# Matmuls with unread results added to TensorE's attention stage

## What was changed

A new function issues matmuls of the 128x128 identity with 512 columns of resident weights, into a bank whose content is not needed. It is called with 40 matmuls before the loop of steps, with two ahead of each half of the row transposes at steps 3 and 7, and with two in each half of the steps 11 to 16. In the late steps the first half also waits for the last projection's result to have been read.

```diff
+            def stay_warm(products, bank):
+
+                for n in range(products):
+                    pe.matmul(banks[:, bank, :], id_r[:], wh[:, 0:S], start=True, stop=True)
+
             def x_turn(b, half):
...
                 if step % 4 == 3 and step + 5 < NG:
                     a_side_free(step, half)
+                    if step > 0:
+                        stay_warm(2, 6)
                     x_turn((step + 5) // 4, half)
+                if step > NG - 6:
+                    if half == 0:
+                        a_side_left(NG - 6)
+                    stay_warm(2, 6)
                 if step % 2 == 0 and step + 4 < NG:
...
+            stay_warm(40, 1)
             for step in STEPS:
                 if step == -2:
                     a_side(step, 0)
```

## The program it belongs to

```python
x = x + 0.5 * ffn(layernorm(x))     # 8 experts, best 2 per row, 2 shared
x = x + attention(layernorm(x))
x = x + 0.5 * ffn(layernorm(x))

kqv = x @ Wqkv + bqkv               # k, q, v: 16 heads of 16
scores = einsum('bsnh,btnh->bnst', k, q) / 4
scores = triu(scores) + -10000.0 * tril(ones, k=-1)
attn = softmax(scores, axis=2)
out = einsum('bnkq,bknh->bqnh', attn, v) @ Wo + bo
```

## Baseline

| | |
|---|---|
| median of three timed runs | 629.33 us (626.75 to 635.09) |
| profiled execution, its own time | 626.05 us |
| span of its trace | 624.3 us |
| TensorE (PE) busy | 513.0 us, 82% |
| VectorE (DVE) busy | 420.4 us, 67% |
| ScalarE (ACT) busy | 267.6 us, 43% |
| chain that ended last: PE, DVE, DMA | 65%, 20%, 6% |

### One profiled run, no edit

One profiled execution on the slowest core, in us unless ns is written; L12 is line 12 of the kernel. 1 busy time (PEld: TensorE's weight loads), 2 busy tenths in 40 slices (PEclk: granted clock), 3 DMA queues, 4 the chain that ended last, 5 costly groups with the idle time before them and its releaser, 6 DMA issues.

```text
span 624.3 us, 11335 instructions
## 1 busy us (share of the span) xinstructions
PE 513.0 (82%) x4034; PEld 426.8 (68%) x4034; DVE 420.4 (67%) x838; ACT 267.6 (43%) x437; POOL 252.3 (40%) x331
## 2 busy tenths in 40 slices
PE   1699999999953558988999998877799999999930
PEld 1388899999942435655656665545498989999920
DVE  5769776565557896655787776815679775565538
ACT  4633453333333216455555555654642543333320
POOL 0400477766451643434343222330100577776430
PEclk9999999999985776887999999988899999999975
DMA  6610474323117763472452753002310563222139
GB/s 248 202 48 35 158 227 136 102 91 91 73 66 269 101 103 49 58 104 45 61 82 39 89 71 36 3 3 80 135 30 13 156 192 106 106 100 93 60 133 321
DMA packets 37215, 64.20 MB, mean 103 GB/s; under 512 B 5740, under 2 KB 23212, under 8 KB 37164
## 3 DMA queue, kind: packets, MB, share of 16 engines
q1 hardware_dynamic: 23388, 36.75, 26.7%
q0 software_dynamic: 7488, 20.46, 9.9%
q10 hardware_dynamic: 6288, 6.29, 2.9%
HBM read 34.02 MB, written 16.52 MB: 81 GB/s over the span
## 4 chain that ended last, share of the span: by engine, by line
PE 65%; DVE 20%; DMA 6%; ACT 4%; issue 4%; SPq 1%; POOL 0%; DVEq 0%; POOLq 0%; ACTq 0%
PE banks L367 15%; PE banks L369 13%; PE banks L368 13%; PE banks L949 6%; DVE smax L1275 5%; PE banks L930 3%; PE banks L1170 3%; PE banks L1152 3%; DVE x L1441 2%; PE banks L899 2%; DMA stage<-w_exp 2%; DVE x L1435 2%; PE banks L1097 1%; PE banks L1037 1%; DVE stats L1403 1%
## 5 line engine op out<-in xcount | busy, mean ns | idle before, releaser
L1275 DVE TENSOR_REDUCE smax<-banks 128x2 f32<-128x1024 f32 (+2 forms) x80 | 96.2, 1217 | 29.6 <-PE banks L913 29.4
L552 POOL DMA_INDIRECT xn<-normal_x,source x64 | 65.3, 1020 | 109.1 <-DVE goal L1595 90.2
L576 POOL DMA_INDIRECT token_y<-ys,goal x78 | 76.1, 976 | 49.2 <-DVE ys L1688 34.8
L634 ACT ACTIVATE prob<-banks 128x1024 f32<-128x1024 f32 x80 | 80.1, 1026 | 30.8 <-PE banks L930 30.7
L496 POOL TENSOR_SCALAR_AFFINE_SELECT prob<-prob 128x256 f32<-128x256 f32 x96 | 36.7, 407 | 74.0 <-ACT prob L634 73.2
L367 PE MATMUL banks<-eh,exh 128*128 x156 | 54.0, 346 | 0.0
L369 PE MATMUL banks<-eh,exl 128*128 x156 | 50.6, 325 | 0.0
L930 PE MATMUL banks<-qst,kst 50*128 50x512 f32 (+3 forms) x256 | 40.5, 377 | 12.2 <-DVE smax L1275 11.1
L368 PE MATMUL banks<-el,exh 128*128 x156 | 50.4, 323 | 0.0
L725 ACT ACTIVATE ehh<-banks 128x512 fp32r<-128x512 f32 x40 | 23.9, 598 | 57.3 <-PE banks L1170 57.3
L367 PE MATMUL banks<-eh,ehh 128*128 x156 | 44.4, 284 | 4.1 <-DVE ehl L1681 4.1
(11 more groups left out here) (197 smaller groups left out, 1380.6 us busy)
## 6 DMA issues: line engine op xcount, KB each, us to landing
stage<-w_exp SPq DMA_DIRECT2D x16, 608.0 KB, 4.1
normal_x<-xn ACTq DMA_DIRECT2D x4, 1024.0 KB, 5.0
qst<-hiT SPq DMA_DIRECT2D x32, 128.0 KB, 3.8
kst<-hiT SPq DMA_DIRECT2D x32, 128.0 KB, 5.9
eh<-token_y SPq DMA_DIRECT2D x8, 512.0 KB, 7.6
x<-x_in SPq DMA_DIRECT2D x4, 512.0 KB, 5.2
qst<-loT SPq DMA_DIRECT2D x16, 128.0 KB, 5.0
kst<-loT SPq DMA_DIRECT2D x16, 128.0 KB, 6.4
```

Of the source, the lines that this page charges most:

```text
L552: pool.indirect_dma_start(out=xs[p % RING][:, c, :], out_offset=None, in_=normal_x[f], in_offset=bass.IndirectOffsetOnAxis(ap=source[:, 2 ...
L576: pool.indirect_dma_start(out=token_y, out_offset=bass.IndirectOffsetOnAxis(ap=goal[:, 2 * p + c:2 * p + c + 1], axis=0), in_=ys[p % 2][:, ...
L634: nc.scalar.activation(prob_all[:, (ROW_UNITS * g + u) % NPR, :, :], pair_of("score", g, u), ACT.Exp, scale=HD ** -0.5).then_inc(s["p"], 1)
L1275: nc.vector.tensor_reduce(dst, o, X, ALU.max).then_inc(s["mx"], 1)
```

## A guess before measuring

In the attention TensorE works strictly in order, with VectorE's combining and row maxima ending most waits up to 300 us. The sum was 629.3 - 1 + 3.5 - 1.7 - 2, about 628 us, range 620 to 634.

## On the chip

Change in run time: -0.83%.

The changed kernel takes 627.56 us (median of 20 executions, 622.63 to 633.64); beside it the kernel before took 632.4 us (20 executions, 626.75 to 638.22). The ratio is 0.9917, with a 95% interval of 0.9892 to 0.9942: 0.8% faster, about 5 us. The ratios leave out executions more than 1.5% above a kernel's fastest, so where a kernel's times spread widely its median is given beside the ratio.

What follows compares the result with a forecast made beforehand.

Steps and rivals of the forecast that it cites:

- In the middle, 8 matmuls at steps 3 and 7 cost up to 1.8 us, and 24 at the late steps 5.5 us, half hidden: together +3.5 us: Attention steps 3, 7 and 11 to 16: added matmuls cost TensorE time, about half of the late ones hidden; +3.5 us.
- Other dips up to 300 us: -2 us: Attention up to 300 us: sparing other dips of the clock gains perhaps as much again as the weighing, -2 us.
- The cost of the late matmuls: Steps 11 to 16: 24 matmuls cost 5.5 us, about half hidden in waits since TensorE is busy 8.24 of 10 us.
- A weighing of 4.04 us at the half clock would take 2.39 us: -1.7 us: Late steps: a half-clock weighing of 4.04 us takes its neighbour's 2.39 us if the clock stays up, -1.7 us.
- The entry: -1 us: Before the attention's first transposes: 40 matmuls might hold the clock, giving back some 2 us if it holds; counted 1 us.
- The prediction's way to slower, 640 us: Clock falls during the 40, delaying transposes 4 us; the 32 others on the path, 7.4 us; about 640 us; slower 0.04.

Runs made afterwards that it cites:

- the first experiments: Only the entry with 40, 60 or 20 matmuls, and all but the entry, against the kernel before (634.01 us): ratios 0.9983, 0.9980, 0.9954, 0.9951.

## Review

### Why the prediction was right in its time and wrong in part of its reasons

The time, 628 us, was close (627.56 us), and faster was the right way. But that the two agree so well is luck. The sum started from 629.33 us, the median of three executions, while 20 executions beside the change had 632.4 us; and the change was put at 1.3 us, from 629.33 to 628 us, where it measured 4.8 us between medians. The two errors nearly cancelled.

**The main cause.** Without the added matmuls TensorE's clock falls, in many executions, from 2.4 to 1.2 GHz late in step 7 or late in step 11 of the attention, or in both, and in step 3 as well; the matmuls that follow, which are on the path, take up to twice as long. The added matmuls at these steps spare most of that. With all 32 matmuls of the steps but none at the entry the kernel took 629.13 us beside 634.01 us (ratio 0.9951, 0.9916 to 0.9987); with only the 8 of steps 7 and 11 it took 629.65 us beside 634.0 us (0.9957, 0.9922 to 0.9991).

The traces of eleven runs, that of before and ten of kernels with all or a part of the change, say the same. Step 7 had its added matmuls in five of them and fell in none; of the six without, it fell in four. Step 11 had them in five and fell in none; of the six without, it fell in three. Each time it stayed at the half clock for 6.8 us. From the weighing of step 7 to that of step 8 it is 12.3 us on average with the matmuls and 13.7 us without (11.5 us where nothing fell, 14.3 to 15.0 us where it did). From the weighing of step 11 to that of step 13 it is 21.2 us with them and 22.4 us without. That is 1.4 + 1.2 = 2.6 us from the two places, as much as the ratio 0.9957 makes of 634 us: 2.7 us, with an interval of 0.6 to 4.9 us. That the kernel before itself falls there in most executions is inferred: its one trace shows no fall in either step, but the mean clocks below do fit.

**In the middle, 8 matmuls at steps 3 and 7 cost up to 1.8 us, and 24 at the late steps 5.5 us, half hidden: together +3.5 us** (half of the two is 3.65 us). This was the step that failed. With these 32 alone the kernel was not slower but 4.9 us faster between medians. The step priced the matmuls as work on the path, and the sum looked for falls of the clock to spare only where the trace showed some, up to 300 us and at the end of the loop. That trace shows no fall between 300 and 414 us. It was one execution of 626.05 us at a mean clock of 0.928, while the 35 executions beside the first experiments ran from 628.08 us at 0.928 to 641.65 us at 0.908, at 0.918 on average. A fall of 6.8 us moves that mean by half of 6.8 over 630, or 0.005: by this estimate the average execution had about two more falls than the one that was read.

**Other dips up to 300 us: -2 us.** This term was given with a "perhaps", and the traces bear it out. From the weighing of step 3 to that of step 5 it is 24.9 us on average in the four traces with the matmuls of step 3 and 26.9 us in the seven without: 2.0 us less.

**The cost of the late matmuls.** That they lie partly on the path was right. From the weighing of step 13 to that of step 16 it is 27.7 and 27.8 us in the two traces that have them and one stretch of 3.4 us at the half clock there, and 26.9 to 27.2 us in the three that have the stretch but not the matmuls. So some 0.7 us of the cost shows. But with steps 12 to 16 alone the kernel took 632.49 us beside 634.0 us (0.9993, 0.9953 to 1.0032): as a whole they cost nothing that can be measured.

**A weighing of 4.04 us at the half clock would take 2.39 us: -1.7 us.** This came in one execution and not in another. In the trace of after, two late weighings took 3.70 us each; in a second traced execution of the same kernel every late one took 2.36 us.

**The entry: -1 us.** The forecast that the 40 matmuls end some 4.7 us ahead of the transposes and that the clock is then gone or about to go was met: 4.83 us of idling, and the transposes at 1.97 us as before. So the 2 us that a clock held to the transposes was to give back did not come in the traces. The 40 alone brought 631.96 us beside 634.01 us (0.9983, 0.9950 to 1.0016), which is told apart neither from nothing nor from the 1 us. With 60, which hold the clock up to the transposes and make these take 1.30 us, it was 632.88 us (0.9980, 0.9942 to 1.0019): this fits the forecast that VectorE's work and not TensorE's clock ends most waits at that place.

The prediction's way to slower, 640 us, in which the clock falls while the 40 run and these hold up the transposes, was not taken: the 40 kept the full clock and were over in 9.53 us.

**Left open.** What each step gives isn't shown by the times. Steps 3 and 7 alone took 632.65 us beside 633.26 us (0.9994, 0.9956 to 1.0031), by the interval a gain of 2.8 us at most, where the traces would give 2.0 + 1.4 us. The traced execution of that kernel kept its clock in steps 3 and 7; it lost it for 6.8 us at the end of the loop instead, in a weighing of 4.39 us. Whether a fall spared early makes a later one likelier, or these 12 executions were merely unlucky, isn't settled. At step 11 the change also adds a wait for the last projection's result, which was not run without the matmuls. And 20 matmuls at the entry alone, whose trace has both falls, came out at 0.9954 (0.9912 to 0.9997), though their mean is only 0.8 us below that of before: a single ratio of this size is weak evidence, and the case for the falls rests on the traces and the runs together.

### What to carry to other kernels

A kernel whose TensorE is nearly but not fully busy can have a different clock from one execution to the next, so the trace of one execution, above all a fast one, need not show what the median pays for: look at the mean clock and the time of all executions before pricing a change that acts on the clock. A few matmuls put into short waits just ahead of dense work on the path can be worth as much as many put into a long idle stretch, or more, since the clock only pays where TensorE is what the others wait for: here 8 in steps 7 and 11 gave a ratio of 0.9957 and 40 in the idle stretch at the entry 0.9983, with intervals that overlap. Such matmuls are cheap where they fill a wait, but not free: from the weighing of step 7 to that of step 8 it is 12.3 us with them and 11.5 us where the clock held without them. And a long idle stretch left behind them can undo them, as the 4.83 us behind the 40 did.

### What the runs showed of the hardware

The clock fell while TensorE was mostly busy. In the run with 20 matmuls at the entry alone, it was busy 1.57 of the 2 us ahead of the fall in step 7, and none of its waits since the weighing, 8 us earlier, was longer than 0.63 us. The Trainium skill, on its page "TensorE: Matmul & The Clock Gate", section "A second HAM failure mode: psum-queue depth-cycling", tells of a kernel whose engine idles briefly but often between groups of matmuls, so that its clock swings between the two levels; the traces agree, with 6.8 us at the half clock behind waits of 0.63 and 0.43 us.

The same order of work falls in one execution and not in the next: the kernel before was busy 7.00 us of 336 to 343 us at the full clock, the kernel with 20 matmuls at the entry 7.00 us of the same stretch at 0.51, with the same order of work since the entry. The waits differ. Of the six traces without added matmuls in step 7, the four that fell are those in which TensorE, after the weighing, waited 0.48 to 0.74 us for a transfer of queries and then 0.27 to 0.54 us for VectorE; the two that did not fall had a single wait there, of 0.48 and 0.67 us. But in step 11 all six traces without added matmuls have both of these waits, and only three fell. So the waits alone don't decide it, and what else does stays open.

Half-clock time is not lost time where TensorE waits: with the 60 at the entry alone the mean clock rose from 0.918 to 0.934 on average, the largest rise of the runs with a part of the matmuls, and the time fell by 1.1 us between medians (ratio 0.9980, 0.9942 to 1.0019); with the 8 matmuls of steps 7 and 11 the mean clock rose from 0.919 to 0.924 only, and the time fell by 4.4 us (0.9957, 0.9922 to 0.9991).
